# Gated MLP with adapters, then a linear layer with adapters: the order of B, B_down and A_one loads and of some roundings

### What does this kernel compute?

```python
# x: (8, 128, 512) f32; W_gate, W_up: (1376, 512); W_down: (512, 1376); adapters A, B of rank 16, one pair per sequence
def lora_add(base, inp, A, B):
    Ab, Bb = A[layer_idx][lora_indices], B[layer_idx][lora_indices]
    t = einsum('bri,bni->bnr', Ab, inp)
    return base + einsum('bor,bnr->bno', Bb, t) * 0.5
gate = lora_add(einsum('bnh,fh->bnf', x, W_gate), x, A_gate, B_gate)
up   = lora_add(einsum('bnh,fh->bnf', x, W_up),   x, A_up,   B_up)
act  = silu(gate) * up
x = x + lora_add(einsum('bnf,hf->bnh', act, W_down), act, A_down, B_down)
low = einsum('bsi,bir->bsr', x, lora_A[labeler_index])          # rank 32
x = x + einsum('bsi,oi->bso', x, W) + einsum('bsr,or->bso', low, lora_B_w) * 0.5
```

### What does the change do?

Four edits. (1) The first two chunks of B (48 KB per sequence and chunk) are loaded by eight DMAs that bring both chunks of a sequence at once, in place of sixteen; their source in DRAM is contiguous over both. ScalarE waits for all eight before it rounds the first chunk. (2) The load and the two roundings of B_down, which stood ahead of the W_down step i = 2 on ScalarE and VectorE (and ahead of the load for i = 4 on SyncE), come at i = 5 (load) and i = 6 (roundings). (3) The loads of A_one and B_one, ahead of the load for i = 4 before, come after the load for i = 8. (4) On VectorE, the "lo" of the last weight sums of chunk 3 comes ahead of the sum C11, and in step f = 3 the "lo" of act 2 comes ahead of the late weight blocks and C12 instead of behind them. No arithmetic is changed, only its order. HC is 4, FC is 11, LATE is 6, FIRST_W is 3, SEQS is 8.

```diff
@@ -167,6 +167,7 @@
         a_gu_loaded = sem("a_gu_loaded")
         a_down_loaded = sem("a_down_loaded")
         a_one_loaded = sem("a_one_loaded")
+        first_b_loaded = sem("first_b_loaded")
         b_loaded = [sem(f"b_loaded{s}") for s in range(2)]
         b_down_loaded = sem("b_down_loaded")
         b_one_loaded = sem("b_one_loaded")
@@ -299,6 +300,12 @@
             def load_gate_up(f, slot):
                 sp.dma_start(w_raw[:, slot, :], w_gate_up[bass.ds(f, 1), :, :].rearrange("a p n -> (a p) n")).then_inc(w_loaded[slot], 16)
 
+            def load_first_b():
+
+                for b in range(SEQS):
+                    sp.dma_start(b_raw[b % 2:STACK:2, :, b // 2 * 2 * P:(b // 2 + 1) * 2 * P],
+                                 b_gate_up[bass.ds(seq[b], 1), 0, :, :, :].rearrange("i p c n -> (i p) c n")).then_inc(first_b_loaded, 16)
+
             def load_b(pair, c):
 
                 for b in range(SEQS):
@@ -334,8 +341,7 @@
             sp.dma_start(own_sb[:, :], own).then_inc(own_loaded, 16)
             sp.wait_ge(w_lo_ready, PIECES)
             load_gate_up(2, 0)
-            load_b(0, 0)
-            load_b(0, 1)
+            load_first_b()
             sp.wait_ge(short_lo_ready, 6)
             load_gate_up(3, 1)
             sp.wait_ge(b_ready, 1)
@@ -365,29 +371,28 @@
             for b in range(SEQS):
                 sp.dma_start(a_down_raw[b % 2][:, b // 2 * FC * RANK:(b // 2 + 1) * FC * RANK],
                              a_down[bass.ds(seq[b], 1), :, :].rearrange("i p n -> (i p) n")).then_inc(a_down_loaded, 16)
-            for i in (2, 3):
+            for i in range(2, FC - 1):
                 sp.wait_ge(down_lo_ready, i - 1)
                 load_down(order[i], i % 2)
-            sp.wait_ge(a_down_lo_ready, 2)
-            for b in range(SEQS):
-                sp.dma_start(b_down_raw[b % 2:GROUP:2, b // 2, :],
-                             b_down[bass.ds(seq[b], 1), :, :].rearrange("i p n -> (i p) n")).then_inc(b_down_loaded, 16)
-            label = indices(1, LABELERS)
-            sp.wait_ge(b_ready, FC)
-            sp.wait_ge(b_down_ready, 1)
-            for b in range(SEQS):
-                sp.dma_start(a_one_raw[:, b * P:(b + 1) * P],
-                             a_one[bass.ds(label[b], 1), :, :].rearrange("i p n -> (i p) n")).then_inc(a_one_loaded, 16)
-            sp.dma_start(b_one_raw, b_one).then_inc(b_one_loaded, 16)
-            for i in range(HC, FC - 1):
-                sp.wait_ge(down_lo_ready, i - 1)
-                load_down(order[i], i % 2)
-                if i == LATE:
+                if i == 5:
+                    sp.wait_ge(a_down_lo_ready, 2)
+                    sp.wait_ge(b_ready, FC)
+                    for b in range(SEQS):
+                        sp.dma_start(b_down_raw[b % 2:GROUP:2, b // 2, :],
+                                     b_down[bass.ds(seq[b], 1), :, :].rearrange("i p n -> (i p) n")).then_inc(b_down_loaded, 16)
+                if i == 6:
                     for k in range(2):
                         load_one(k)
                     sp.wait_ge(act_lo_ready, FC)
                     for k in range(HC):
                         sp.dma_start(x_full[:, k, :], x_t[k * P:(k + 1) * P, :]).then_inc(x_again[k], 16)
+                if i == 8:
+                    label = indices(1, LABELERS)
+                    sp.wait_ge(b_down_ready, 1)
+                    for b in range(SEQS):
+                        sp.dma_start(a_one_raw[:, b * P:(b + 1) * P],
+                                     a_one[bass.ds(label[b], 1), :, :].rearrange("i p n -> (i p) n")).then_inc(a_one_loaded, 16)
+                    sp.dma_start(b_one_raw, b_one).then_inc(b_one_loaded, 16)
             sp.wait_ge(down_lo_ready, FC - 2)
             load_down(1, 0)
             sp.wait_ge(down_lo_ready, FC - 1)
@@ -465,7 +470,10 @@
 
             def hi_of_b(f):
                 slot = f % 2
-                act.wait_ge(b_loaded[slot], 16 * SEQS * (f // 2 + 1))
+                if f < 2:
+                    act.wait_ge(first_b_loaded, 16 * SEQS)
+                else:
+                    act.wait_ge(b_loaded[slot], 16 * SEQS * (f // 2))
                 nc.scalar.copy(b_stack[:, slot, :], b_raw[0:STACK, slot, :]).then_inc(b_hi_ready, 1)
 
             def hi_of_t(use, stack, t):
@@ -625,13 +633,14 @@
             silu_of_c12(LAST, FC - 1)
             hi_of_a_down(0)
             hi_of_a_down(1)
-            act.wait_ge(b_down_loaded, 16 * SEQS)
-            nc.scalar.copy(down_short_hi[SHORT:P], b_down_raw).then_inc(b_down_hi_ready, 1)
             for i in range(2, FC - 1):
                 act.wait_ge(down_step_done, i - 1)
                 hi_of_down(i, 16 * (i // 2 + 1), i % 2)
                 if i + LATE < FC:
                     hi_of_late_act(i + LATE)
+                if i == LATE:
+                    act.wait_ge(b_down_loaded, 16 * SEQS)
+                    nc.scalar.copy(down_short_hi[SHORT:P], b_down_raw).then_inc(b_down_hi_ready, 1)
                 if i >= FC - 3:
                     hi_of_one(i - (FC - 3))
             act.wait_ge(down_loaded[0], 16 * (PAIRS + 1))
@@ -811,8 +820,8 @@
             lo_of_b(3)
             lo_of_act(1, first_banks(1)[1], SHORT)
             multiply(2, up_banks(0), up_banks(0), silu)
+            lo_of_late(0, 1)
             c11(1, FIRST_W, 1)
-            lo_of_late(0, 1)
             lo_of_mix(2, T3)
             lo_of_front(2, 0)
 
@@ -833,10 +842,10 @@
                 add_kept(kept[1], up_bank(s), c22_ready)
                 lo_of_mid(n, 1 - s)
                 c11(n + 1, f + 1, 1 - s)
+                if f == FIRST_W:
+                    lo_of_act(2, up_banks(0))
                 lo_of_late(n, 1 - s)
                 c12(n, f, s)
-                if f == FIRST_W:
-                    lo_of_act(2, up_banks(0))
                 if f in split_in:
                     lo_of_act(split_in[f], halves(first_act if f == 5 else act_row(split_in[f])))
                 if f + 2 < FC:
@@ -887,12 +896,13 @@
             multiply_second(LAST, FC - 1)
             lo_of_a_down(0)
             lo_of_a_down(1)
-            dve.wait_ge(b_down_hi_ready, 1)
-            lo(down_short_lo[SHORT:P], b_down_raw, down_short_hi[SHORT:P], b_down_ready)
             for i in range(2, FC - 1):
                 lo_of_down(i, i % 2)
                 if i + LATE < FC:
                     lo_of_late_act(i + LATE)
+                if i == LATE:
+                    dve.wait_ge(b_down_hi_ready, 1)
+                    lo(down_short_lo[SHORT:P], b_down_raw, down_short_hi[SHORT:P], b_down_ready)
                 if i >= FC - 3:
                     lo_of_one(i - (FC - 3))
 
```

### What does the profiler show before the change?

How to read it: one execution, slowest core, us unless ns; L and a number is a source line. 1 busy time by engine, 2 the same in 40 slices (tenths; PEclk the granted TensorE clock), 3 DMA queues, 4 the chain that set the end, 5 groups by cost and what they waited for, 6 DMA issues and landing times.

```text
span 247.5 us, 3271 instructions
## 1 busy us (share of the span) xinstructions
PE 228.9 (92%) x1105; PEld 190.4 (77%) x1105; DVE 157.8 (64%) x228; ACT 108.3 (44%) x165; POOL 2.6 (1%) x6
## 2 busy tenths in 40 slices
PE   7699899989999999999999904999999999999995
PEld 3589888867788888888788703788888898888885
DVE  2687799899797898989886509031125994040264
ACT  5673696656355666647555225121114431020130
POOL 1000000000000000000000000000000200000000
PEclk9989999999999999999999995799999999999999
DMA  4972551134323414132034011566211100000017
GB/s 156 362 210 62 149 149 26 32 72 142 118 55 110 131 33 118 45 103 77 12 82 120 11 32 52 152 238 272 83 47 42 42 0 3 0 0 0 3 53 286
DMA packets 16432, 22.77 MB, mean 92 GB/s; under 512 B 2722, under 2 KB 10818, under 8 KB 16418
## 3 DMA queue, kind: packets, MB, share of 16 engines
q1 hardware_dynamic: 16418, 22.59, 29.6%
HBM read 20.48 MB, written 2.10 MB: 91 GB/s over the span
## 4 chain that ended last, share of the span: by engine, by line
PE 73%; DVE 9%; SPq 7%; DMA 4%; ACT 3%; issue 3%; DVEq 0%
PE psum L949 31%; PE psum L1000 26%; PE psum L1168 4%; SPq L305 4%; PE psum L1013 3%; DMA full<-x_t 2%; PE psum L1189 2%; PE psum L1237 2%; DVE parts L665 2%; DVE w_lo L665 2%; SPq L373 2%; PE psum L959 2%; PE psum L968 1%; DVE full L734 1%; DVE t_both L665 1%
## 5 line engine op out<-in xcount | busy, mean ns | idle before, releaser
L1000 PE MATMUL psum<-parts,w_hi 128*128 128x512 f32 x224 | 70.1, 394 | 1.7 <-DVE w_lo L665 0.9
L949 PE MATMUL psum<-parts,w_hi 128*128 128x512 f32 x176 | 48.4, 397 | 1.9 <-DVE parts L665 1.9
L1000 PEld LDWEIGHTS psum<-parts,w_hi 128*128 128x128 f32 x224 | 39.9, 189 | 9.2 <-issue 1.5
L1000 PE MATMUL psum<-parts,w_lo 128*128 128x512 f32 x112 | 43.6, 389 | 0.0
L665 DVE TENSOR_TENSOR w_lo<-w_raw,w_hi 128x256 fp32r<-128x256 f32 (+4 forms) x45 | 22.0, 509 | 31.8 <-ACT w_hi L603 26.5
L949 PEld LDWEIGHTS psum<-parts,w_hi 128*128 128x128 f32 x176 | 33.6, 193 | 9.2 <-ACT w_hi L528 2.3
L949 PE MATMUL psum<-early_act,w_hi 128*128 128x512 f32 x88 | 25.9, 420 | 9.4 <-DVE w_lo L665 9.4
L949 PEld LDWEIGHTS psum<-early_act,w_hi 128*128 128x128 f32 x88 | 17.6, 206 | 13.6 <-DVE w_lo L665 9.8
L949 PE MATMUL psum<-parts,w_lo 128*128 128x512 f32 x88 | 27.7, 397 | 0.0
L1000 PEld LDWEIGHTS psum<-parts,w_lo 128*128 128x128 f32 x112 | 21.0, 188 | 4.7
L665 DVE TENSOR_TENSOR parts<-full,parts 128x1024 fp32r<-128x1024 f32 (+1 forms) x18 | 19.8, 1103 | 5.6 <-ACT parts L531 3.0
(11 more groups left out here) (105 smaller groups left out, 284.6 us busy)
## 6 DMA issues: line engine op xcount, KB each, us to landing
w_raw<-w_gate_up SPq DMA_DIRECT2D x10, 512.0 KB, 3.5
b_raw<-b_gate_up SPq DMA_DIRECT2D x88, 48.0 KB, 2.1
full<-x_t SPq DMA_DIRECT2D x6, 512.0 KB, 6.2
w_raw<-w_down SPq DMA_DIRECT2D x11, 256.0 KB, 2.8
out_t<-full SPq DMA_DIRECT2D x7, 256.0 KB, 2.3
full<-x_t SPq DMA_DIRECT2D x4, 256.0 KB, 4.0
w_raw<-w_one SPq DMA_DIRECT2D x4, 256.0 KB, 2.9
w_raw<-w_gate_up SPq DMA_DIRECT2D x4, 128.0 KB, 4.7
```

The lines of the kernel that those rows point to most:

```text
L949: mm = nc.tensor.matmul(out[:, n, :], w, v[:, n, :], start=first and w is w_h and v is v_h, stop=False)
L1000: mm = nc.tensor.matmul(out, w, v[k], start=first and k == 0 and w is w_h and v is v_hi, stop=closes and k == 1 and w is w_l, skip_group_c ...
```

### How long did it take before?

| | before |
|---|---|
| time, median of three runs (lowest to highest) | 250.89 us (248.87 to 251.12) |
| the profiled execution: its own time / its span | 249.46 us / 247.5 us |
| TensorE busy (share of the span) | 228.9 us (92%) |
| VectorE busy | 157.8 us (64%) |
| ScalarE busy | 108.3 us (44%) |
| mean granted clock of TensorE, share of full speed | 0.971 |
| loads of B for gate and up: count, KB each, issue to landing | 88, 48.0 KB, 2.1 us |

### What was expected?

TensorE, busy for 92% of the span, was taken to bound the kernel; 9.4 + 3.2 + 1.2 + 0.9 + 0.8 = 15.5 us off 250.9 gives 235.4, put at 235.6 us, range 233.6 to 238.5.

### Did it help?

| | before | after |
|---|---|---|
| time, median (lowest to highest) | 251.0 us (248.87 to 251.68, four runs) | 232.7 us (232.2 to 233.2, four runs) |
| the profiled execution: its own time / its span | 249.46 / 247.5 us | 232.69 / 230.9 us |
| TensorE busy | 228.9 us (92%) | 224.1 us (97%) |
| mean granted clock of TensorE | 0.971 | 1.0 |

Each ratio here leaves out the executions of before that took over 1.5% longer than its fastest on that occasion, so it can differ from the quotient of the two medians.

What follows compares the result with a forecast made beforehand.

Steps and rivals of the forecast that it cites:

- The main cause of the gain: Ahead of W_down step i = 2: the 9.4 us wait goes whole, plus 3.2 us of low clock in that step.
- What moved later: B_down is not needed for some 40 us; its roundings (1.90, 2.29 us) fit on idle engines; A_one comes later still.
- The 1.7 us of VectorE's order: TensorE's waits for w_lo (0.9 us) and early_act (0.8 us) go, through lo_of_late and taking act 2 first.
- the 1.2 us for the first adapters: TensorE's 1.2 us wait for t_both goes, as eight loads of B land some 5 us earlier than sixteen.
- four pauses of TensorE: Waits the change acts on: 9.4 us before W_down step i = 2, t_both 1.2, w_lo 0.9, early_act 0.8.
- The strongest way to a slower kernel: W_down stage: low clock without rests, seven steps at 7.24 us cost 22.1 us, giving 257.5 us; slower by over 1%: 0.02.

### Why was the prediction right in its direction and 2.9 us short?

The change took 18.3 us off (251.0 to 232.7); the forecast was 235.6 us, a gain of some 15. The main cause, worth 12.0 us, is that a pause of 9.4 us of TensorE ahead of one W_down step is gone, and with it the low clock behind it. The second, worth 4.0 to 4.6 us where the forecast had 1.2, is that the first two chunks of B land earlier.

- **The main cause of the gain was named rightly.** TensorE waited 9.4 us for the weights of the third W_down step, because ScalarE and VectorE had B_down to round first and ScalarE stood 8.8 us until its loads had landed, and the step behind the pause took 7.24 us instead of 4.08. The forecast gave both 12.6 us. With loads and roundings of that stage put back alone the kernel took 244.7 us, 12.0 more, and the pause was there with 9.5 us. The clock was a real part of it: with 36 matmuls, whose result is not used, run in the pause, the step fell from 6.80 to 4.38 us and the kernel to 242.4 us. In the trace of before the granted clock was 0.50 from 152 to 156 us, behind the pause, and 1.00 from 160 us on. The Trainium skill, "TensorE: Matmul & The Clock Gate", section "What's actually happening", describes two clocks, 1.2 GHz by default and 2.4 GHz while the engine is kept busy; the trace agrees, for the four matmuls behind the pause of before took 2.08 us where four take 1.07 us later on.
- **What moved later cost nothing**, as the forecast said. B_down is rounded at 155 us and needed at 181; TensorE has no wait in the W_down stage or behind it. The later loads of A_one and B_one were not tried by themselves. Nor did the place of the load matter: with B_down loaded two steps earlier and rounded at the same late place, the kernel took 233.3 us and no step waited.
- **The 1.7 us of VectorE's order** (waits of 0.9 and 0.8 us) came as forecast: with the old order alone the kernel took 234.1 us, 1.4 more, and showed waits of 0.9 and 0.9 us.
- **The step that failed is the 1.2 us for the first adapters.** The forecast put down 1.2 us for TensorE's wait there, and nothing for the clock. The eight loads in place of sixteen were worth 4.0 to 4.6 us: with sixteen loads alone the kernel took 237.3 us. The forecast took the wait as one trace showed it, as if it were the lateness of B. It was only what another delay had left of it. In the profiled execution of before TensorE had run between 12 and 20 us at a mean granted clock of 0.84 and came to the adapters at 30.0 us; in the trace with sixteen loads alone the clock there was 1.00 and it came at 28.8 us, while B's second chunk, which hangs on SyncE's issues, was rounded from 27.3 us on, against 26.9 us before. The wait was then 2.7 us, and behind it TensorE's clock fell, for another 1.5 us. Nine matmuls with an operand of zeros in that wait brought the matmuls behind it back to full speed. The forecast counted a low clock behind the long pause, but none behind this one, where its trace showed none.
- **The forecast counted four pauses of TensorE and left out the start.** The trace of before has a further wait of 1.9 us ahead of 10 us, and the low clock behind it shows in its third slice. The change does not act on it, but it sets how much of B's lateness can be seen. The forecast then took its terms from this one execution, of 249.5 us, and subtracted them from a median of 250.9 us. The two traced executions differ by 16.6 us in span: 12.6 and 1.7 us as forecast, and 2.2 us by which the first adapters start earlier, not 1.2, are 16.5 of them.
- **The strongest way to a slower kernel**, a low clock in the W_down stage now that TensorE never rests, did not come: the mean granted clock was 1.0, with 224.1 us of work in 230.9.

The three parts, measured each by putting it back alone, are 12.0 + 4.6 + 1.4 = 18.0 us of the 18.3; measured against the kernel that loads B_down two steps earlier, which was timed on the same occasion, the first two are 11.4 and 4.0 us, so the parts are known no better than to about half a microsecond. With 4.6 in place of 1.2 and the other terms as forecast, 250.9 - 12.6 - 4.6 - 1.7 gives 232.0 us. Only one execution of before was traced (249.5 us, against a median of 251.0), so that the others had the longer wait is inferred and not shown. It is inferred from this sum, from the sixteen-load kernel, and from their times: of 14 further executions of before that took 248.0 to 253.8 us, six lay at 250.7 to 251.3 us, all with a mean granted clock of 0.973. They took longer than the traced one, whose clock was 0.971 and so no higher, and that points to longer waits.

### What carries over to other kernels?

A wait that one trace shows is the distance between two chains, not the size of the delay: ask for each side what set its time, and what the wait would be if the other side had not been held up. Terms that are read from one execution belong to that execution's time, so compare it with the median before you subtract. Work that nobody needs yet does harm where it stands ahead of work that is needed next on an engine that runs in order: here a rounding of 1.9 us, which had to wait 8.8 us for its load, and one of 2.3 us behind it held up TensorE for 9.4 us. The gain from taking such a pause away is the pause and the slow matmuls behind it.

### What did the runs show of the hardware?

- **Behind a rest of 2.7 us ahead of the first adapters the clock fell; behind one of 1.2 us at the same place it did not.** Behind 2.7 us, 12 matmuls took 2.40 us instead of 1.44, at a granted clock of 0.50 from 33 to 35 us; behind 1.2 us they took 1.44 us, at 1.00. Each is one trace.
- **At the start, a wait does not settle it alone.** VectorE's first parts kept TensorE waiting for 1.1 to 2.8 us in eight traces of nearly the same start. Behind waits of 1.9, 2.5 and 2.8 us the granted clock from 12 to 20 us was 0.84, 0.79 and 0.82, and the 36 matmuls behind them took 9.9 to 10.06 us; behind 1.1, 1.3, 1.4, 1.8 and 2.3 us it was 1.00, and they took 8.4 to 8.6 us where the chain has them as one piece. The 1.9 and the 2.3 us stand the wrong way round, and what tells them apart was not tried.
- **The issue of a load cost SyncE the same for twice the bytes.** Sixteen loads of 48 KB took 11.86 us to issue, eight of 96 KB 5.97 us, 0.74 and 0.75 us each; from issue to landing the median was 2.1 and 2.4 us. Other groups of eight loads of 48 KB took 5.4 us (before) and 5.9 us (after), 0.67 and 0.74 us each. The Trainium skill, "Perfetto Trace Analysis", section "DMA Optimizations", notes that splitting a DMA into smaller pieces may let some of it start sooner. The traces agree for the first piece and show the price for the last: with sixteen loads alone the first chunk was rounded from 20.8 us on, against 21.8 us after the change, but the second from 27.3 us on, and the adapters, whose t ScalarE rounds only behind both chunks, started 2.6 us later.
